# Maxima and shifts of the first batch in three pieces, x(1) and the magnitudes of w_down inside its heads, value products between its query and key products, and the last batch's down products in other places

## The edit

The maxima of heads 0 to 7 stay ahead of the first batch's heads, those of heads 8 to 15 are computed within heads 0 to 8, and their shifts follow in two more transfers. The normalisation and transposes of x(1) and the four magnitude passes of w_down lie within heads 0 to 4; the value products of the first batch lie between its query, key and maximum products; the last two comparisons of w_fc come after the first shifts. In the first batch VectorE scales the outputs of nine heads, ScalarE those of heads 6 to 12 (before, ScalarE scaled all 16). In the last batch eight of the twelve quarter pieces of the down product stay in the heads; the four of the last block are divided into parts of 5, 5, 4 and 2 steps behind the transposes of x2, and the final step of that block follows the last of them. To keep buffers free there, the last batch holds y, the residual, x1 and the result of that block in the space of the query, key and value weights.

```diff
-QK_AT = {1: (0, 0), 2: (0, 1), 3: (1, 0), 4: (1, 1), 7: (2, 0), 8: (2, 1), 11: (3, 0), 12: (3, 1)}
+USUAL_QK_AT = {1: (0, 0), 2: (0, 1), 3: (1, 0), 4: (1, 1), 7: (2, 0), 8: (2, 1), 11: (3, 0), 12: (3, 1)}
+FIRST_QK_AT = {4: (0, 0), 5: (0, 1), 6: (1, 0), 7: (1, 1), 9: (2, 0), 10: (2, 1), 12: (3, 0), 13: (3, 1)}
...
+FIRST_HEADS = 8
+OWN_MAX_AT = {0: 8, 1: 9, 2: 10, 3: 11, 5: 12, 6: 13, 7: 14, 8: 15}
+OWN_SHIFT_AT = {4: (8, 12), 9: (12, 16)}
+FIRST_X_AT = {1: (0,), 2: (1,), 3: (2, 3)}
...
-LAST_DOWN_AT = {h: [divmod(n + 4, 4)] for n, h in enumerate((0, 1, 2, 4, 7, 8, 9, 10, 12, 13, 14, 15))}
-LAST_FINAL_AT = {6: 1, 11: 2}
+LAST_DOWN_AT = {h: [divmod(n + 4, 4)] for n, h in enumerate((0, 2, 3, 5, 7, 8, 10, 11))}
+LAST_FINAL_AT = {6: 1, 12: 2}
+LATE_DOWN = (0, 5, 10, 14, FC)
...
-LARGE_AT = {3: 0, 4: 1, 5: 2, 6: 3}
...
+LARGE_AT = {6: 0, 7: 1, 9: 2, 11: 3}
+MAGNITUDE_AT = {1: 0, 2: 1, 3: 2, 4: 3}
+THRESHOLD_AT = 5
...
+SCALED = range(6, 13)
...
+                def own_shift_in(step):
+                    h0, h1 = OWN_SHIFT_AT[step]
+                    sp.wait_ge(g_drained, g0 + G["own shift", step] + 1)
+                    for half in (HI, LO):
+                        sp.dma_start(qk[96 + half:97 + half, 0, h0:h1, :].rearrange("o h (b t) -> o (h b) t", b=TB),
+                                     m_own[:, h0 // 4 % 2, half, :]).then_inc(shift_rows, 16)
...
                         row = TB * j if isinstance(j, int) else sp.snap(TB * j)
                         sp.dma_start(xres, x_v[:, bass.ds(row, TB), :]).then_inc(xres_in, 16)
+                    if setup and g < 2:
+                        own_shift_in(sorted(OWN_SHIFT_AT)[g])
                     if nxt:
...
+                    pe.wait_ge(wv_low, 1)
+                    values(0)
                     max_pass(1, 1, in_general=True)
                     max_pass(2, 1)
                     queries_keys(2, 0)
                     max_pass(3, 1, in_general=True)
+                    values(1)
                     queries_keys(2, 1)
                     max_pass(4, 1)
+                    values(2)
                     queries_keys(3, 0)
                     max_pass(5, 1, in_general=True)
+                    gamma_total(0)
+                    values(3)
                     queries_keys(3, 1)
                     max_pass(6, 1)
-                    gamma_total(0)
-                    pe.wait_ge(wv_low, 1)
-                    for tb in range(TB):
-                        values(tb)
-                        max_pass(7 + tb, 1, in_general=(tb % 2 == 0))
-                    for c in range(EC):
-                        value_bias_projected(c)
-                        max_pass(11 + c, 1, in_general=(c % 2 == 0))
-                    max_pass(15, 1, in_general=True)
+                    max_pass(7, 1, in_general=True)
                     return
...
-                    x_turn(0)
-                    x_turn(1)
+                    for c in range(EC):
+                        value_bias_projected(c)
...
-                if setup:
-                    x_turn(2)
-                    x_turn(3)
...
                 for h in range(HEADS):
+                    if setup and h in OWN_SHIFT_AT:
+                        own_shift(h)
+                    for tb in FIRST_X_AT.get(h, ()) if setup else ():
+                        x_turn(tb)
...
                             gamma_total(1)
+                        if setup and h in OWN_MAX_AT:
+                            max_pass(OWN_MAX_AT[h], in_general=True, own=True)
                         if nxt and h in STEP_MAX:
                             max_pass(STEP_MAX[h], 1, in_general=True)
                         weigh(h)
...
-                    x2_turn(2)
-                    x2_turn(3)
+                    for tb in range(TB):
+                        x2_turn(tb)
+                        if last:
+                            ffn_blocks(TB - 1, *LATE_DOWN[tb:tb + 2])
+                        elif tb < 2:
+                            values(2 + tb)
...
-                    values(0)
-                    values(1)
-                    magnitudes(1, wdown_in, 0)
-                    values(2)
-                    magnitudes(1, wdown_in, 1)
-                    values(3)
-                    magnitudes(1, wdown_in, 2)
                     return
...
                 for h in range(HEADS):
+                    for tb in FIRST_X_AT.get(h, ()) if setup else ():
+                        x_turned(tb)
+                        if tb + 2 < TB:
+                            normalise(tb + 2)
...
                     if here and h + 1 < HEADS:
                         exponents(h + 1)
-                    if setup and h:
+                    if setup and h - 1 in SCALED:
                         scaled(h - 1)
                     if setup and h == 0:
-                        magnitudes(1, wdown_in, PIECES - 1)
+                        for n in range(12, HEADS):
+                            act.wait_ge(first_stacked[n], 48)
+                        act.wait_ge(ln_ready[LX], 2)
+                        normalise(0)
+                        normalise(1)
+                    if setup and h in MAGNITUDE_AT:
+                        magnitudes(1, wdown_in, MAGNITUDE_AT[h])
                     if prev and here and h in FINISH_AT:
...
-                    scaled(HEADS - 1)
                 if here:
...
                     maxima(4, 1)
+                    magnitude(0)
+                    v_low(2)
                     qk_low(3, 0)
-                    magnitude(0)
                     maxima(5, 1, in_general=True)
+                    thresholds(0)
+                    v_low(3)
+                    large(0, 0)
                     qk_low(3, 1)
                     maxima(6, 1)
-                    thresholds(0)
-                    large(0, 0)
+                    large(0, 1)
                     maxima(7, 1, in_general=True)
-                    large(0, 1)
-                    v_low(0)
-                    maxima(8, 1)
...
                     halve_maxima()
+                    large(0, 2)
+                    large(0, 3)
                     projection_bias()
-                    x_low(0)
-                    x_low(1)
...
+                    if setup and h == THRESHOLD_AT:
                         magnitude(1)
+                    if setup and h in OWN_SHIFT_AT:
+                        own_halves(h)
+                    for tb in FIRST_X_AT.get(h, ()) if setup else ():
+                        x_low(tb)
                     if nxt and h in QK_AT:
...
+                        if setup and h in OWN_MAX_AT:
+                            maxima(OWN_MAX_AT[h], in_general=True, own=True)
```

More of the change, by code:

```diff
@@ L83 @@
 XT = [("xT", tb) for tb in range(TB)]
-FIRST_MAX = {h: [("first max", 3 * h + i) for i in range(3)] for h in range(1, HEADS, 2)}
+FIRST_MAX = {h: [("first max", 3 * h + i) for i in range(3)] for h in range(1, FIRST_HEADS, 2)}
 FIRST_USES = (ROT[0:2] + [("bias", 0)] + XT[0:2] + ROT[2:3] + XT[2:4] + ROT[3:8] + FIRST_MAX[1] + FIRST_MAX[3]
-              + FIRST_MAX[5] + [("gamma", 0)] + sum((FIRST_MAX[h] for h in range(7, HEADS, 2)), []))
-SIDE = ([("qk", (g, which)) for g in range(EC) for which in range(2)] + [("v", tb) for tb in range(TB)] + [("v bias", 0)])
+              + FIRST_MAX[5] + [("gamma", 0)] + FIRST_MAX[7])
+SIDE = [("qk", (0, 0)), ("qk", (0, 1)), ("qk", (1, 0)), ("qk", (1, 1)), ("v", 0), ("qk", (2, 0)), ("v", 1), ("qk", (2, 1)),
+        ("v", 2), ("qk", (3, 0)), ("v", 3), ("qk", (3, 1)), ("v bias", 0)]
 def scores_in_general(h, nxt):
@@ L98, in general_plan @@
         return {name: k for k, name in enumerate(FIRST_USES)}
+    QK_AT, STEP_MAX = (FIRST_QK_AT, FIRST_STEP_MAX) if setup else (USUAL_QK_AT, USUAL_STEP_MAX)
     uses = []
     if setup:
-        uses += [("shift", 0)] + XT
+        uses += [("shift", 0)]
     for u in range(0 if setup else FC):
@@ L106, in general_plan @@
     for h in range(HEADS):
+        uses += [("own shift", h)] if setup and h in OWN_SHIFT_AT else []
+        uses += [("xT", tb) for tb in FIRST_X_AT.get(h, ())] if setup else []
         uses += [("qk", QK_AT[h])] if nxt and h in QK_AT else []
+        uses += [("own max", 3 * OWN_MAX_AT[h] + i) for i in range(3)] if setup and h in OWN_MAX_AT else []
         uses += [("next max", 3 * STEP_MAX[h] + i) for i in range(3)] if here and nxt and h in STEP_MAX else []
@@ L132, in score_plan @@
     if nxt and not here:
-        uses += [("next max", h) for h in range(0, HEADS, 2)]
+        uses += [("next max", h) for h in range(0, FIRST_HEADS, 2)]
     return {use: 3 * k for k, use in enumerate(uses)}
@@ L268, in build, with result @@
         SQ_STEPS = 3 * FC
+        def result(tb, last):
+            return late if last and tb == TB - 1 else xn[:, tb % 2, :]
         def down_bank(tb, here):
@@ L363, in iteration @@
                 G, g0 = general_plan(prev, here, nxt, setup), general_base(j)
```

(109 more changed lines are left out.)

77 lines of the change are left out of this document (33 added, 44 removed).

## What the kernel has to compute

```
x = x + layernorm(attn(layernorm(x)))          # 8 batches of 512 x 512, 16 heads, causal softmax times E ** -0.5
x = x + layernorm(ffn(layernorm(x)))
ffn(x) = bitlinear(gelu(bitlinear(x, w_fc)), w_proj)
bitlinear(x, w) = xhat @ (sign(round(w / (mean(abs(w)) + 1e-6))) * mean(abs(w))).T,  xhat from layer_norm(x), eps 1e-6
```

## Where the time went without the edit

| | before |
|---|---|
| median of 3 runs | 1288.59 us (1287.7 to 1288.65) |
| profiled execution | 1288.33 us, span 1286.4 us |
| PE busy | 1181.6 us (92%) |
| DVE busy | 987.9 us (77%) |
| ACT busy | 776.7 us (60%) |
| POOL busy | 565.5 us (44%) |
| granted TensorE clock, mean | 0.975 |
| first exponential of the first batch starts | 97.36 us |
| exponentials of its last head start | 167.40 us |
| projection of the last batch starts | 1190.59 us |
| first product of the last feed-forward | 1217.79 us |

### Its profile

How to read it: one execution, slowest core, us unless ns; L and a number is a source line. 1 busy time by engine, 2 the same in 40 slices (tenths; PEclk the granted TensorE clock), 3 DMA queues, 4 the chain that set the end, 5 groups by cost and what they waited for, 6 DMA issues and landing times.

```text
span 1286.4 us, 24812 instructions
## 1 busy us (share of the span) xinstructions
PE 1181.6 (92%) x9300; PEld 650.2 (51%) x9300; DVE 987.9 (77%) x2876; ACT 776.7 (60%) x1470; POOL 565.5 (44%) x630
## 2 busy tenths in 40 slices
PE   7868889999999999999999999999999999988797
PEld 5425444555455554555445554555545554555343
DVE  5877768788797878879787887968887787868634
ACT  5659755575466655675466655666466755567390
POOL 1152415931288114950379204961259312971250
PEclk9978899999999999999999999999999999998799
DMA  9341320021200230011300231012300221000100
GB/s 340 82 144 27 83 58 1 3 58 50 92 1 15 67 89 31 2 41 52 107 2 2 59 100 42 2 26 67 107 2 2 59 67 41 2 2 26 42 1 33
DMA packets 48414, 65.10 MB, mean 51 GB/s; under 512 B 8580, under 2 KB 33188, under 8 KB 47142
## 3 DMA queue, kind: packets, MB, share of 16 engines
q1 hardware_dynamic: 48294, 63.51, 16.8%
HBM read 29.63 MB, written 8.39 MB: 30 GB/s over the span
## 4 chain that ended last, share of the span: by engine, by line
PE 54%; DVE 30%; ACT 10%; issue 3%; POOL 3%; DMA 1%; SPq 0%; POOLq 0%; ACTq 0%; DVEq 0%
PE gen L498 18%; PE down L542 16%; DVE score L1204 8%; PE pv L610 5%; DVE hT L1085 4%; PE score L570 4%; DVE gen L1204 2%; DVE probs L1085 2%; ACT probs L889 2%; PE gen L561 2%; PE score L583 2%; DVE mx L1204 1%; POOL rstd L1579 1%; DVE qkn L1311 1%; DVE bn L1235 1%
## 5 line engine op out<-in xcount | busy, mean ns | idle before, releaser
L1579 POOL TENSOR_TENSOR rstd<-veps,mhalf 128x1 f32<-128x1 f32 (+1 forms) x104 | 66.9, 644 | 497.6 <-DVE veps L1284 356.1
L889 ACT ACTIVATE probs<-score 128x512 f16<-128x512 f32 x360 | 190.1, 528 | 110.2 <-PE score L570 110.1
L498 PE MATMUL gen<-x2T,t1T 128*128 128x512 f16 x1024 | 242.4, 382 | 4.0 <-ACT x2T L823 2.5
L1085 DVE TENSOR_TENSOR probs<-score,probs 128x512 f16<-128x512 f32 x360 | 199.7, 595 | 55.2 <-ACT score L891 54.7
L542 PE MATMUL down<-t2T,hT 128*128 128x512 f16 x960 | 221.3, 382 | 0.0
L891 ACT ACTIVATE score<-score 128x512 f32<-128x512 f32 x360 | 192.8, 536 | 0.0
L498 PE MATMUL gen<-xT,wa 128*128 128x512 f16 x672 | 156.2, 383 | 4.5 <-DVE mx L1204 4.0
L1085 DVE TENSOR_TENSOR hT<-gen,hT 128x512 f16<-128x512 f32 x160 | 108.4, 684 | 63.3 <-ACT gen L848 25.4
L498 PEld LDWEIGHTS gen<-x2T,t1T 128*128 128x128 f16 x1024 | 95.4, 98 | 109.2 <-ACT x2T L823 5.2
L847 ACT ACTIVATE hT<-gen,gam 128x512 f16<-128x512 f32 x128 | 88.0, 688 | 95.8 <-PE gen L498 95.7
L1204 DVE CUSTOM_DVE_ANT_0 score<-score,mask_rows 128x512 f32<-128x512 f32 (+3 forms) x312 | 142.9, 519 | 0.0
(11 more groups left out here) (170 smaller groups left out, 1854.9 us busy)
## 6 DMA issues: line engine op xcount, KB each, us to landing
qk<-qkn SPq DMA_DIRECT2D x360, 64.0 KB, 2.0
xo<-x SPq DMA_DIRECT2D x8, 1024.0 KB, 5.4
hT<-x SPq DMA_DIRECT2D x8, 1024.0 KB, 6.6
out<-xn SPq DMA_DIRECT2D x32, 256.0 KB, 2.2
hT<-w_fc SPq DMA_DIRECT2D x4, 1024.0 KB, 16.2
hT<-w_down SPq DMA_DIRECT2D x4, 1024.0 KB, 5.1
t2T<-w_qk SPq DMA_DIRECT2D x4, 512.0 KB, 7.5
probs<-w_v SPq DMA_DIRECT2D x1, 1024.0 KB, 10.2
```

The source lines that it names most:

```text
L498: mm = nc.tensor.matmul(bank[:, :], a, b, start=(start and n == 0), stop=(stop and n == len(pairs) - 1))
L889: nc.scalar.activation(probs[:, h % 2, HI, 512 * i:512 * i + n], bank[:, 0:n], ACT.Exp, scale=1.0 / S_UP)
L1085: return V.tensor_tensor(out, whole, hi, ALU.subtract)
```

## Timing with the edit

New time over old: 1.0111, so slower.

The changed kernel took 1302.89 us (median of 4 runs, 1300.76 to 1303.16) against 1288.62 us before: a ratio of 1.0111, 95% interval 1.0095 to 1.0127. It is 1.1% slower; the forecast was 1291.5 us, 1281 to 1300. The profiled execution took 1302.75 us, its span is 1301.0 us, the mean granted clock 0.967.

The account below looks back on a forecast made before the run. TensorE's products and VectorE's maxima, then the shift rows' DMA, bound the start; ScalarE bounds heads 1 to 4. Start 2 us won, heads 16 lost, 1 regained, last batch 7 and 2 won: about +3, 1291.5 us, range 1281 to 1300.

Parts of the forecast that it names:

- The shift rows are held by the ternary steps of w_fc: Ahead of the first batch's heads: ternary steps end near 90 us, so first exponentials start at about 95 instead of 97.4.
- The heads take 89 us instead of 72.6, 16 us lost: First batch's heads: magnitude passes on ScalarE in heads 1 to 4, seven later heads at 6.6 us; 16 us lost.
- The end of the heads gives back 1 us: End of the first batch's heads: 1 us regained of the 16 lost.
- The last batch gives 9 us: Last batch: four down pieces moved into the normalisations' idle time win 7 us, the last block's final step 2 more.
- The net of about +3 us: Whole kernel: first batch loses about 12 us, last batch wins 7 and 2; net about +3 us.
- The strongest way to the other side: First batch: ternary steps do not hold the shifts, heads start 12 us sooner, about 1281 us; faster by over 0.2%: 0.33.

## Afterwards

### Why the prediction was right on the start and wrong on the size

**Main cause.** The change makes the first batch's heads 23.4 us longer (70.0 to 93.5 us from the first exponential of head 0 to that of head 15), because three kinds of work moved into them from ahead of them. With three magnitude passes put back ahead of the heads they were 7.8 us shorter, with the maxima of heads 8 to 15 put back 8.5 us, with the normalisation and transposes of x(1), the next batch's input, and the old places of the query and key products 3.6 us, and with all three 19.2 us. The other 4.2 us are not tied to a part; among what stays changed are the scaling of nine heads on VectorE and the two later shift transfers, which stand in SyncE's queue ahead of the transfers of queries and keys and, with all three put back, twice in the chain. Of the time that should have been won ahead of the heads only 1.4 us arrived, as the shift rows waited 13.4 us in a queue. With the rows issued early the loss fell from 1.11% to 0.49%: the wait is over half of the loss, and the longer heads are enough for a loss without it.

**The shift rows are held by the ternary steps of w_fc, so the first exponential comes at about 95 us.** Right: it came at 96.0. The chain ran through the comparison at 66.1 us (forecast about 68), GpSimd until 89.3 (forecast near 90) and the queue, behind the fourth piece of w_down. The comparison came 2 us sooner than forecast and the 16 steps took 1 us longer, which in part cancel. With the rows issued ahead of three of the pieces, the first exponential came at 83.4 us.

**The heads take 89 us instead of 72.6, 16 us lost.** The mechanism was right and the size was not: this is the step that failed. From the first exponential to the end of head 15's they took 96.0 us. The forecast had priced the seven later heads that hold a query or key product at 6.6 us each, from one such head before, and that price held: they took 46.5 us together, 6.6 each (5.5 to 9.2), where the same seven took 32.7 before. Part of that is luck, as one of the seven also holds the fourth magnitude pass (3.9 us), which the forecast had in the heads ahead of them. The longest, 9.2 us, holds a comparison of w_down of 1.2 us, a shift transpose that waits for the last maximum, and twelve products that took 4.46 us at a granted clock of 0.60, against 2.78 at full clock. So of the 89 us some 43 were left for all the rest, and the rest took 49.5: there the 7 us are missing. 32.0 us of it are the exponentials of head 0 to those of head 5, against 22.4 before. ScalarE bound them, as forecast, with 29.9 us of work where it had 22.4, but it also stood idle for 2.1 us, which it had not before. With three magnitude passes put back ahead of the heads its work there fell by 7.4 us and the stretch by 4.2 only, since maxima and transposes of x(1) were the next to hold it. The forecast named ScalarE's work for these heads and no wait beside it. How it shared the 43 us out among the heads is not on record, so the exact share of each stays open.

**The end of the heads gives back 1 us.** Right: 0.9.

**The last batch gives 9 us: 7 from four down pieces and 2 from the last block's final step.** Too high by the two traces: it gave 6.4. With the down product back in the heads and the rest kept, the last batch was 5.7 us longer, and the kernel 0.6% slower than the changed one by device times. But the same last batch took 151.1 to 156.2 us in six traces, longest where the granted clock of its heads was 0.91 and not 0.97, and the kernel before and the one with the product back ran at 0.91. So that the new places win something is shown, and neither 7 nor 2 nor 5.7 us is. The last part of the moved block (0.86 us) stands between the last transpose and the first product of the last feed-forward.

**The net of about +3 us.** It was +14.6 in the traces. Of the 11.6 us missing, 7.4 are the heads, 2.6 the last batch (with the spread just told) and 0.6 the start; 1 is my own sum, whose terms lose 13 us in the first batch where I wrote 12, and 4 in all where I wrote 3.

**The strongest way to the other side, heads 12 us sooner and 1281 us, faster.** The experiment made that way real and denied its end: with the shift rows issued early the heads began 14.0 us sooner than in the kernel before, and the kernel was still 0.49% slower than it (interval 0.32 to 0.65%). Had I put the heads at their true length, this way would have had to be priced as no gain.

### What to carry to other kernels

Work moved out of a stage is won only if the next thing that ends the stage is also ready; look down the in-order queue that carries the result and ask what each transfer ahead of it waits for. Work moved into a stage is not priced by the busy engine's idle share: in these heads, where PSUM banks pass from product to ScalarE to VectorE to product, an addition cost half to two thirds of its length (eight maxima of 1.9 us, 15.2 in all, cost 8.5 us, and 11.6 us of magnitude passes 7.8), and behind head 5 it did so with every engine idle for a fifth of the time or more. And idle time ahead of a stage has to be counted for everything that is put into it together: put back alone, the magnitude passes moved the first exponential by nothing, x(1) by 0.5 us and the maxima by 3.9, but all three together by 14.7.

Where two single traces are compared, look first at how much the same code varies between traces: the first batch's heads here repeated within 0.4 us (93.5 and 93.1), the last batch only within 5.

### What the runs showed of the hardware

SyncE's queue did not pass a transfer by another that waited: shift rows ready at 76.4 us were issued at 89.7, and in the run with x(1) ahead of the heads twelve transfers were issued 0.6 us apart, 7.7 us of the chain. Behind a transfer of 1 MB issued just ahead, the shift rows took 4.37 us to land (4.50 in the run with one piece of w_down ahead of them), against 2.14 us where the last such piece had been issued over 10 us earlier. The Trainium skill, "DMA: Bandwidth & Descriptors", section "Queues, rings and completion order", states that SyncE's transfers use one row of rings and that each DMA engine takes descriptors in ring order; these landing times agree with it.

The granted clock was low when the heads began: 0.64 from 75 to 100 us, where PE was busy 8.53 of 25 us, and 0.57 from 100 to 125, so mostly at the lower level, 1.2 GHz, while PE was again busy 18.59 of 25 us. Twelve products took 3.85 us at 123.5 us, at a clock of 0.69, and 2.6 to 2.8 us where the clock was full. The Trainium skill, "TensorE: Matmul & The Clock Gate", section "What's actually happening", says that the throttled state is the default and that activity releases it; the fall behind the idle stretch agrees.

The clock had a small part in the longer heads. The run with the last batch's down product back has the same first batch as the changed kernel; the clock of its heads 0 to 5 was 0.69 and they took 31.5 us, against 0.59 and 32.0. With x(1) ahead of the heads the clock there was 0.85, and they took 31.5 us as well. From head 5 to head 15 the mean clock was 0.86 both in the kernel before and in the changed one. Of the eight groups of twelve query or key products, four took 3.7 to 4.7 us in the changed kernel and two took 3.7 and 3.8 before, where the others took 2.8; by that some 3.5 of the 23.4 us are the clock's in these products (an estimate). With the magnitudes ahead the clock of heads 0 to 5 was 0.78; how much of the 4.2 us won there is the clock's was not measured by itself.
